# One 64-column product per token for the gates, with ScalarE and GpSimd between the bank and the multiplication

### Which function is being tuned?

```python
h = jnp.einsum('bnd,bnhkd->bnhk', xn, wd)          # wd = table_down[indices]
h = jax.nn.gelu(h, approximate=False) * jax.nn.softmax(scores, axis=-1)
out = jnp.einsum('bnhk,bnhkd->bnd', h, wu)         # wu = table_up[indices]
```

### What does the change do?

Each token now takes one product with 64 columns: the two halves of the gate stand side by side in the bank instead of being added there. ScalarE copies each half block (8 tokens, 512 columns) to SBUF, GpSimd adds the two gate halves of each half block, and VectorE multiplies the sum, now in SBUF, into `grid`. VectorE's multiplication lags by two blocks instead of one, and the up products by ten blocks instead of nine.

```diff
+        cell_out = [a.take(TB, PIECES, YC) for _ in range(2)]
+        cell_sum = [a.take(TB, YC) for _ in range(3)]
...
             def gate(n):
 
-                dve.wait_ge(S["cell_ps"], n + 1)
+                dve.wait_ge(S["cell_sum"], 2 * (n + 1))
                 part = grid[:, :, n * TB:(n + 1) * TB]
-                V.tensor_tensor(part, B[n % 4][:, :].rearrange("p (t j) -> p j t", t=TB), part, ALU.mult)\
+                V.tensor_tensor(part, cell_sum[n % 3].rearrange("p t j -> p j t"), part, ALU.mult)\
                     .then_inc(S["cell_ready"], 1)
...
                 if n >= 2:
-                    dve.wait_ge(S["cell_ps"], n - 1)
+                    dve.wait_ge(S["cell_ps"], 2 * (n - 1))
...
-                else:
-                    gate(n - 1)
-                if n in (BLOCKS_OF_TILE * 2 + 3, BLOCKS_OF_TILE * 3 + 3):
+                elif n >= 2:
+                    gate(n - 2)
+                if n in (BLOCKS_OF_TILE * 2 + 4, BLOCKS_OF_TILE * 3 + 4):
                     add_tile(n // BLOCKS_OF_TILE - 2)
+            gate(T // TB - 2)
             gate(T // TB - 1)
...
+            for n in range(T // TB):
+                for half in range(2):
+                    act.wait_ge(S["cell_ps"], 2 * n + half + 1)
+                    if n >= 2:
+                        act.wait_ge(S["cell_sum"], 2 * (n - 2) + half + 1)
+                    nc.scalar.copy(cell_out[n % 2][:, half * TB // 2:(half + 1) * TB // 2],
+                                   B[2 * (n % 2) + half][:, :].rearrange("p (t i j) -> p t i j", t=TB // 2, i=PIECES))\
+                        .then_inc(S["cell_out"], 1)
...
-            delay = BLOCKS_OF_TILE + 1
+            delay = BLOCKS_OF_TILE + 2
             for n in range(T // TB):
                 hx, hy, hw = hots[n % 2]
                 pe.wait_ge(S["hot_ready"], n + 1)
-                if n >= 4:
-                    pe.wait_ge(S["cell_ready"], n - 3)
-                for t in range(TB):
-                    for i in range(PIECES):
-                        last = nc.tensor.matmul(B[n % 4][:, t * YC:(t + 1) * YC], hx[:, :, t], hw[:, i, :, t],
-                                                start=(i == 0), stop=(i == PIECES - 1))
-                last.then_inc(S["cell_ps"], 1)
+                for half in range(2):
+                    if n >= 2:
+                        pe.wait_ge(S["cell_out"], 2 * (n - 2) + half + 1)
+                    for t in range(TB // 2):
+                        last = nc.tensor.matmul(B[2 * (n % 2) + half][:, t * 2 * YC:(t + 1) * 2 * YC],
+                                                hx[:, :, half * TB // 2 + t], hw[:, :, :, half * TB // 2 + t],
+                                                start=True, stop=True)
+                    last.then_inc(S["cell_ps"], 1)
                 if n >= delay:
                     up(n - delay)
...
+        def peer_gpsimd(pool):
+
+            for n in range(T // TB):
+                if n >= 3:
+                    pool.wait_ge(S["cell_ready"], n - 2)
+                for half in range(2):
+                    pool.wait_ge(S["cell_out"], 2 * n + half + 1)
+                    tt = slice(half * TB // 2, (half + 1) * TB // 2)
+                    nc.gpsimd.tensor_tensor(cell_sum[n % 3][:, tt, :], cell_out[n % 2][:, tt, 0],
+                                            cell_out[n % 2][:, tt, 1], ALU.add).then_inc(S["cell_sum"], 1)
```

More of the change, by code:

```diff
@@ L208, in build @@
             "sim_ps", "sim_ready", "sim_used", "score_ready", "score_exp", "entry_ready", "entT_ready",
-            "entry_ps", "hot_ready", "cell_ps", "cell_ready",
+            "entry_ps", "hot_ready", "cell_ps", "cell_out", "cell_sum", "cell_ready",
             "tab_in0", "tab_in1", "up_in", "shared_in", "down_ps", "down_act", "up_ps", "hid_peer",
@@ L1935, in _ @@
                 if PE_:
+                    peer_gpsimd(pool)
                     pool.wait_ge(S["rows_ready"], 4)
```

### What did one profiled run look like?

One profiled execution on the slowest core, in us unless ns is written; L12 is line 12 of the kernel. 1 busy time (PEld: TensorE's weight loads), 2 busy tenths in 40 slices (PEclk: granted clock), 3 DMA queues, 4 the chain that ended last, 5 costly groups with the idle time before them and its releaser, 6 DMA issues. The chain is left out here.

```text
span 2840.7 us, 36659 instructions
## 1 busy us (share of the span) xinstructions
PE 2164.5 (76%) x13236; PEld 1645.8 (58%) x13236; DVE 1784.1 (63%) x5864; ACT 525.1 (18%) x941; POOL 286.6 (10%) x276
## 2 busy tenths in 40 slices
PE   5895929986986469878959199869865598699990
PEld 4792329655853259547924187548632495488880
DVE  3794997345867987337958984358769972411112
ACT  2222300112222100123223000222222001122220
POOL 2120000210300000211200001103000002100006
PEclk9696958976888769876979589877888598799995
DMA  9000110103000110140001101030001101266654
GB/s 227 8 1 0 53 60 1 40 23 75 1 1 23 30 60 1 40 90 8 1 0 52 60 1 39 24 75 1 1 15 38 60 1 40 77 194 216 208 185 141
DMA packets 145865, 154.39 MB, mean 54 GB/s; under 512 B 86830, under 2 KB 118354, under 8 KB 143650
## 3 DMA queue, kind: packets, MB, share of 16 engines
q1 hardware_dynamic: 111458, 86.20, 10.8%
q10 hardware_dynamic: 26752, 49.89, 5.7%
q0 software_dynamic: 7488, 16.08, 2.3%
HBM read 127.75 MB, written 24.38 MB: 54 GB/s over the span
## 5 line engine op out<-in xcount | busy, mean ns | idle before, releaser
L1438 PE MATMUL bank<-arena 128*128 128x32 f16 x4096 | 291.5, 249 | 31.9 <-DVE arena L1348 31.9
L1438 PEld LDWEIGHTS bank<-arena 128*128 128x128 f16 x4096 | 284.6, 158 | 47.9 <-DVE arena L1348 23.9
L1423 PE MATMUL bank<-arena 128*128 128x256 f32 x1024 | 249.7, 394 | 0.0
L522 POOL DMA_INDIRECT arena<-in_emb,id_row x80 | 77.7, 971 | 1474.7 <-PE bank L1423 1448.0
L1401 PE MATMUL bank<-xT,arena 128*128 128x512 f32 x512 | 222.8, 593 | 1.2 <-DMA arena<-in_downT 1.0
L1423 PEld LDWEIGHTS bank<-arena 128*128 128x128 f32 x1024 | 193.8, 197 | 23.2
L1021 DVE SCALAR_TENSOR_TENSOR arena<-arena,long_w 128x512 f32<-128x512 f32 x248 | 180.7, 790 | 0.0
L1408 PE MATMUL bank<-ident,arena 128*128 128x128 f32 x48 | 12.3, 430 | 217.1 <-DVE arena L1308 110.6
L1825 DVE COPY arena<-bank 128x512 f32<-128x512 f32 x38 | 26.3, 692 | 229.7 <-PE bank L1770 229.7
L1401 PEld LDWEIGHTS bank<-xT,arena 128*128 128x128 f32 x512 | 96.9, 190 | 125.0 <-issue 112.5
L1198 POOL TENSOR_TENSOR arena<-arena,level_mask 128x512 f32<-128x512 f32 x96 | 114.5, 1204 | 534.4 <-ACT arena L911 385.7
(11 more groups left out here) (357 smaller groups left out, 4000.2 us busy)
## 6 DMA issues: line engine op xcount, KB each, us to landing
arena<-in_W ACTq DMA_DIRECT2D x76, 512.0 KB, 5.0
arena<-in_fir_long SPq DMA_DIRECT2D x8, 2048.0 KB, 18.0
arena<-in_downT SPq DMA_DIRECT2D x64, 256.0 KB, 2.8
arena<-in_up SPq DMA_DIRECT2D x16, 1024.0 KB, 8.1
arena<-rows_d ACTq DMA_DIRECT2D x38, 256.0 KB, 3.0
outs_d<-arena SPq DMA_DIRECT2D x38, 256.0 KB, 4.6
arena<-in_W SPq DMA_DIRECT2D x8, 1024.0 KB
rows_d<-arena SPq DMA_DIRECT2D x15, 256.0 KB, 4.6
```

Source lines behind the costliest of these rows:

```text
L522: nc.gpsimd.indirect_dma_start(rows[:, t, EMB_AT[i]:EMB_AT[i] + EMB[i]], None, ins[f"emb{i}"], bass.IndirectOffsetOnAxis(ap=id_row[:, i, t ...
L1423: last = nc.tensor.matmul(B[6 + t % 2][:, 0:D], grid[:, j, t * P:(t + 1) * P], tab_u[:, j, :], start=(j == 0), stop=(j == XC - 1))
L1438: last = nc.tensor.matmul(B[n % 4][:, t * YC:(t + 1) * YC], hx[:, :, t], hw[:, i, :, t], start=(i == 0), stop=(i == PIECES - 1))
```

### How fast was the old version?

| what | before |
|---|---|
| median of the timed runs | 2852.63 us |
| the profiled execution, its own time | 2842.55 us |
| span of the profiled execution | 2840.7 us |
| busy share of PE / DVE / ACT / POOL | 76% / 63% / 18% / 10% |
| gate stage of the first sequence, from its first product to the last up product | 409.6 to about 542.1 us |
| 409.60 to 434.00 us (no up products yet) | PE busy 20.18, DVE busy 23.92 of 24.40 us; granted clock 0.50 |
| 434.86 to 518.00 us (products and up products) | PE busy 83.00, DVE busy 63.78 of 83.14 us; granted clock 0.96 |
| last up products, 80 matmuls from 524.57 us | 17.50 us |

### What did the forecast say?

VectorE, slowed by GpSimd's sums, was taken to bound all 32 blocks: 32 x 3.85 = 123, plus 19.6 and 1 us, 144 us a sequence against 133. That adds 43 us in all: 2896 us, range 2835 to 2940.

### Did it help?

The edit cost 2.4% of the run time.

The change makes the kernel slower: 2920.36 us (median of four, 2917.14 to 2921.68) against 2852.01 us (median of four, 2843.31 to 2853.45). The ratio is 1.0245, 95% interval 1.0222 to 1.0267.

A forecast was written before the change was run, and what follows sets the result against it.

The forecast's parts named there:

- VectorE and GpSimd take turns, and what it costs: Gate stage: GpSimd's sums hold up VectorE's operations with two SBUF operands; two 256-element sums cost 0.9 to 1.1 us a block.
- VectorE becomes the limit of all 32 blocks: Gate stage: VectorE sets the pace of every block at 3.75 to 4.0 us, above TensorE's 3.2 us.
- the multiplication costs the same from SBUF: VectorE's multiplication into `grid`: no shorter from SBUF, so VectorE's own work stays at 2.87 us a block.
- the case that the prediction had added up: Gate stage of one sequence: 32 x 3.85 = 123, plus 19.6 and 1 us, makes 144 us against 133.
- a 64-column product takes 75 to 85 ns with its weight load: TensorE in the gate stage: 16 products take about 1.3 us, so it needs about 3.2 us a block, not 3.9.
- TensorE's lower clock might cost more: Gate stage: a TensorE with gaps is granted the lower clock longer; allowed for by the range's top, 2940 us.
- the two engines might overlap, with 2800 us: Gate stage: f16 operations don't hold up GpSimd; 120 us a sequence, kernel 2800 us; chance of faster overall 0.2.

### Why was the prediction right in its range and its direction, and where it was off?

The main cause of the 68 us: GpSimd's sums hold up VectorE, which has no time to spare in this stage. The two `hw` operations of a block went from 0.76 to 1.69 us. With the sums cut to 32 of 256 elements and all else left alone, they were back at 0.76 us, the gate stage of a sequence fell from 151.9 to 131.0 us (132.1 before the change), and the kernel took 2840 us instead of 2920. The second cause is VectorE's multiplication, which takes 1.09 us instead of 0.69 since it reads its operand in steps from SBUF: with the sum read side by side, in the wrong order, and the full sums left in, the kernel took 2880 us. With small sums and that read together it took 2815.

**That VectorE and GpSimd take turns, and what it costs: right.** The prediction put the two sums of a block at 0.9 to 1.1 us of VectorE's time, from an attention stretch where the same VectorE operation took 1.47 us beside GpSimd and 0.69 us without. It was 0.93 us in the blocks without up products. The Trainium skill, page "SBUF — State Buffer", section "Who interferes with whom", says that a VectorE instruction with two SBUF inputs contends with a GpSimd instruction that reads SBUF, and not with one that only writes it. The traces agree: `hw` took 1.69 us beside sums, and 0.76 us with a GpSimd fill of 0.31 us, which only writes, inside it. For a write as long as the sum it is not shown.

**That VectorE becomes the limit of all 32 blocks: right.** It is busy 41.95 of 42.40 us in the early part and 89.84 of 91.60 us in the later one, and most blocks are 4.22 us in both.

**That the multiplication costs the same from SBUF: wrong, and this is the term that was mis-sized.** The prediction had 3.85 us a block, and it is 4.22. The missing 0.4 us is the multiplication, 1.09 us instead of 0.69. It reads the sum in steps of 128 bytes. With the sum read as it lies it took 0.68 us, the early blocks 3.85 us, and the kernel 2880 us instead of 2920. The prediction took 0.69 us from the old read, which had the same step but came from the bank in PSUM, where it cost nothing extra. That is the main reason why the measured 2920 us lies 24 us above the predicted 2896: in the traces the stage grew by 19.8 us and not by 11. (Four times 8.8 us would be 35; the profiled execution of before, 2842.55 us, is one of its quicker ones, so the traces differ by 79 us and the medians by 68.) An error the other way hid part of it: with the multiplication at 0.68 us, the case that the prediction had added up, the stage was 141.5 us and not 144, and most of the later blocks were 3.7 us and not 3.85.

**That a 64-column product takes 75 to 85 ns with its weight load: wrong, without an effect on the time.** It takes 137 ns, so 16 of them need 2.20 us where 32 narrow ones needed 2.27. The estimate took the 71 ns of the narrow pair as a price that grows little with the width. The step between the columns broke it: `hw` is read in steps of 32 bytes, and with the 64 columns side by side the pair took 76 ns. For each column read in steps that is 2.1 ns (137 / 64), and 2.2 ns for the narrow pair (71 / 32). That the narrow pair too was limited by its columns is not shown: 71 ns is also close to the 76 ns of 64 columns side by side, and no run reads 32 columns side by side. As VectorE set the pace, putting the columns side by side moved the stage by 0.5 us only. But the step is why the change had so little to win: TensorE's own limit went from 3.9 to 3.72 us a block, not to 3.2. With the two costs of VectorE undone as well, columns side by side took the stage from 130.3 to 111.3 us and the kernel from 2815 to 2760. The page "SBUF — State Buffer" of the Trainium skill, section "Door 1: The DMA port swizzle", says that SBUF has lines of 16 bytes and that each access that crosses to a new line pays a penalty. The two measured reads agree, with 137 against 76 ns for a step of 32 bytes and 1.09 against 0.68 us for a step of 128 bytes.

**That TensorE's lower clock might cost more: it did not.** The granted clock was 0.50 (1.2 GHz) for about 46 us at the start of the stage, where before it had been 0.50 for about 32 us. After that it was 1.00 but for two short falls. VectorE was busy for 3.93 us or more of every 4 from 416 to 540 us, so TensorE's clock was not what held the stage.

**That the two engines might overlap, with 2800 us: did not happen** with sums that read SBUF. And the overlap alone would not have brought 2800 us: with small sums, which leave `hw` at 0.76 us, the kernel took 2840. Only with the multiplication read as it lies and the columns side by side as well did it take 2760 us. So three costs stood in the way and not one.

What stays open: kernels with nearly the same gate stage (131.0 and 130.3 us) differ by 25 us in total, mostly by time that lies outside the changed stage. There the same 16 matmuls took 9.92 us at a granted clock of 0.72 in the kernel before and 7.13 us at 1.00 in the quicker of these two; why it was granted the full clock earlier is not shown.

### What carries over to other kernels?

Before work is moved to GpSimd, look whether VectorE is the limit or close to it in that stage and whether its operations read two SBUF operands, as these did: then GpSimd's sums lengthen VectorE's operations, by 0.93 us for two f32 sums of 256 elements here. When an operand moves from PSUM to SBUF, or a product gets wider, look at the step between its elements first: here 1024 columns in steps of 32 bytes took 2.27 us as 32 products and 2.20 us as 16, so fewer and wider instructions won nothing. And a rate read from old rows (71 ns a pair) is a price per instruction only if a second shape says so.

### What did the runs show of the hardware that was not expected?

- TensorE's product with 64 f16 columns read in steps of 32 bytes took 137 ns with its weight load, and 76 ns with the columns side by side. The weights (`hx`) were read in steps of 32 bytes both times; what that costs no run shows. The 2.20 us for 16 was the same at a granted clock of 0.50 and at 1.00, so this price doesn't go with TensorE's clock.
- VectorE's f32 multiplication of 512 elements took 1.09 us with one operand in steps of 128 bytes in SBUF, 0.68 us with it side by side, and 0.69 us with the same step in PSUM; the other operand lay in SBUF each time.
- A GpSimd sum of 32 elements took 0.25 us with VectorE's operations out of its way and 1.01 us when it started inside an `hx` operation, which took its usual 1.22 us. A GpSimd fill of 256 elements took 0.31 us every time, also inside `hx` and `hw`.
